# Relative attention: the row maxima are subtracted by GpSimd, and a slot's products are regrouped

### What is the reference?

```python
# b, s, d = 8, 512, 128; h = 16 heads of 8
content = jnp.einsum('bhik,bhjk->bhij', q, k) / scale
offsets = jnp.clip(idx[None, :] - idx[:, None], -w, w) + w          # w = 128
rp = jnp.einsum('bhik,rk->bhir', q, Wr) + br                        # bias of each query by distance
pos = jnp.take_along_axis(rp, offsets, axis=-1)                     # skewed into the score's layout
attn = jax.nn.softmax(content + pos, axis=-1)
out = jnp.einsum('bhij,bhjk->bhik', attn, v)
```

### Which lines change?

GpSimd subtracts `mx` from `t` in place, two slots before the turn. The three-part split, its turn, the copy of rows and the 3-row matmul are gone, with their tiles and semaphores. ScalarE copies both bias pairs (VectorE copied the second). TensorE's order in a slot is now both `R`, both `S`, miscellaneous, values, both `T`; it was `R S T` of the first pair, values, `R S T` of the second. The ring's order follows.

```diff
-    AHEAD, LEAD, BEHIND = 6, 3, 1
+    AHEAD, LEAD, SHIFT, BEHIND = 6, 3, 2, 1
...
-        for pair in range(2):
-            for kind, u in (("R", n + AHEAD), ("S", n + LEAD), ("T", n)):
+        for kind, u in (("R", n + AHEAD), ("S", n + LEAD), ("T", n)):
+            for pair in range(2):
                 if live(u):
                     ring[kind, u, pair] = len(ring)
...
# GpSimd
-                def row_parts(pair):
-                    a = pair % 2
-                    pool.wait_ge(max_done, 8 * pair + 8)
...
-                    link(pool.tensor_copy(z[0], mx[:, a]))
-                    link(pool.tensor_tensor(mr[:, a], mx[:, a], z[0], ALU.subtract))
-                    link(pool.tensor_copy(z[1], mr[:, a]))
-                    pool.tensor_tensor(z[2], mr[:, a], z[1], ALU.subtract).then_inc(rows_split, 1)
+                def shift(n):
+                    for g in range(4):
+                        pool.wait_ge(max_done, 4 * n + g + 1)
+                        pool.tensor_scalar(t[:, n % 4, g], t[:, n % 4, g], mx[:, n % 4, g:g + 1], None, ALU.subtract
+                                           ).then_inc(shifted, 1)
...
# TensorE
                 def turned(n, pair):
                     ps = room("T", n, pair)
-                    pe.wait_ge(max_done, 4 * n + 2 * pair + 2)
+                    pe.wait_ge(shifted, 4 * n + 2 * pair + 2)
                     for e in range(2):
                         for j in range(TILES):
-                            pe.matmul(ps[:, e, j * 128:(j + 1) * 128], t[:, n % 4, 2 * pair + e, j * 128:(j + 1) * 128],
-                                      ident[:], start=(j == 0), stop=False, is_transpose=True, skip_group_check=True)
-                    if pair == 0:
-                        pe.wait_ge(rows_ready, n // 2 + 1)
-                    for e in range(2):
-                        r = 32 * (2 * pair + e)
-                        ins = pe.matmul(ps[:, e].rearrange("p (j i) -> p j i", j=TILES), minus[r:r + 3],
-                                        mrow[r:r + 3, n // 2 % 2, n % 2].unsqueeze(1).to_broadcast([3, TILES, 128]),
-                                        start=False, stop=True, skip_group_check=True)
+                            ins = pe.transpose(ps[:, e, j * 128:(j + 1) * 128], t[:, n % 4, 2 * pair + e, j * 128:(j + 1) * 128],
+                                               ident[:])
                     ins.then_inc(turned_ready, 1)
...
-                    elif kind == "m":
-                        pe.wait_ge(rows_split, a + 1)
-                        for k in range(2):
-                            ins = pe.matmul(psX[:, k * 128:(k + 1) * 128], mz[:, a % 2, k].rearrange("p g r -> p (g r)"),
-                                            ident16[:], start=True, stop=True)
...
                 for n in range(FIRST, LAST):
-                    if live(n + AHEAD):
-                        biases_of(n + AHEAD, 0)
-                    if live(n + LEAD):
-                        scores(n + LEAD, 0)
-                    if live(n):
-                        turned(n, 0)
-                    if n % 2 and task(n):
+                    for pair in range(2):
+                        if live(n + AHEAD):
+                            biases_of(n + AHEAD, pair)
+                    for pair in range(2):
+                        if live(n + LEAD):
+                            scores(n + LEAD, pair)
+                    if task(n):
                         misc(n)
                     if live(n - BEHIND):
                         values(n - BEHIND)
-                    if live(n + AHEAD):
-                        biases_of(n + AHEAD, 1)
-                    if live(n + LEAD):
-                        scores(n + LEAD, 1)
-                    if live(n):
-                        turned(n, 1)
-                    if n % 2 == 0 and task(n):
-                        misc(n)
+                    for pair in range(2):
+                        if live(n):
+                            turned(n, pair)
...
# ScalarE
                 for n in range(FIRST, LAST):
                     if live(n + AHEAD):
-                        take_biases(n + AHEAD)
-                    if live(n):
-                        probabilities(n, 0)
-                    if n % 2 and task(n):
-                        rows(n)
+                        take_biases(n + AHEAD, 0)
+                        take_biases(n + AHEAD, 1)
+                    if task(n):
+                        misc(n)
                     if live(n - BEHIND) and (n - BEHIND) % 4 == 3:
                         gather(n - BEHIND)
                     if live(n):
+                        probabilities(n, 0)
                         probabilities(n, 1)
-                    if n % 2 == 0 and task(n):
-                        misc(n)
...
# VectorE
                 for n in range(FIRST, LAST):
                     if live(n + LEAD):
                         highest(n + LEAD, 0)
-                    if live(n + AHEAD):
-                        take_biases(n + AHEAD)
-                    if live(n + LEAD):
                         highest(n + LEAD, 1)
-                    if n % 2 == 0 and task(n):
+                    if task(n):
                         misc(n)
```

More of the change, by code:

```diff
@@ L3014, in task @@
         if n % 2:
-            pair = (n + 1) // 2
-            return ("m", pair) if 0 <= pair < NS // 2 else None
+            return None
         kind, b = EVEN.get(n % SLOTS), n // SLOTS
@@ L3041, in relative_attention @@
         ident = st.sb("ident", [128, 128])
-        ident16 = st.sb("ident16", [128, 128], BF16)
         wq = st.sb("wq", [128, 128])
@@ L3057, in relative_attention @@
         plus = st.sb("plus", [128, 128], BF16)
-        minus = st.sb("minus", [128, 128], BF16)
         xT = st.sb("xT", [128, T])
@@ L3072, in relative_attention @@
         t = st.sb("t", [128, 4, 4, T])
[L3073 to L3076, removed]
+        mx = st.sb("mx", [128, 4, 4])
         va = st.sb("va", [128, 2, TILES, WV])
@@ L3102, in relative_attention @@
         rel_ready = st.sem("rel_ready")
-        rel_taken_a = st.sem("rel_taken_a")
-        rel_taken_v = st.sem("rel_taken_v")
+        rel_taken = st.sem("rel_taken")
         rel_stored = [st.sem(f"rel_stored{j}") for j in range(4)]
@@ L3108, in relative_attention @@
         max_done = st.sem("max_done")
-        rows_split = st.sem("rows_split")
-        rows_ready = st.sem("rows_ready")
+        shifted = st.sem("shifted")
         turned_ready = st.sem("turned_ready")
@@ L3188, in store_biases @@
                     it = n % 4
-                    sp.wait_ge(rel_taken_a, n + 1)
-                    sp.wait_ge(rel_taken_v, n + 1)
+                    sp.wait_ge(rel_taken, 2 * n + 2)
                     if n >= 4:
@@ L3228, in _ @@
                 pool.memset(pos[:].rearrange("p a g t -> p (a g t)"), 0.0).then_inc(set_done, 1)
-                pool.memset(mz[:].rearrange("p a k g r -> p (a k g r)"), 0.0).then_inc(ones_ready, 1)
                 pool.memset(plus[:], 1.0).then_inc(ones_ready, 1)
-                pool.memset(minus[:], -1.0).then_inc(ones_ready, 1)
                 pool.memset(rest[:], 0.0).then_inc(pool_step, 1)
@@ L3280, in lay_out @@
                                        ).then_inc((laid_k if w else laid_q)[s].sem, 16)
-                def row_parts(pair):
-                    a = pair % 2
-                    pool.wait_ge(max_done, 8 * pair + 8)
-                    if pair >= 2:
-                        pool.wait_ge(misc_ready, misc_used["m", pair - 2] + 1)
-                    z = [mz[:, a, :, :, j] for j in range(3)]
-                    link(pool.tensor_copy(z[0], mx[:, a]))
-                    link(pool.tensor_tensor(mr[:, a], mx[:, a], z[0], ALU.subtract))
-                    link(pool.tensor_copy(z[1], mr[:, a]))
-                    pool.tensor_tensor(z[2], mr[:, a], z[1], ALU.subtract).then_inc(rows_split, 1)
+                def shift(n):
[3 more added lines that the diff above has]
+                                           ).then_inc(shifted, 1)
                 for n in range(FIRST, LAST):
                     i, b = n % SLOTS, n // SLOTS + 1
-                    if n % 2 and task(n):
-                        row_parts(task(n)[1])
+                    if live(n + SHIFT):
+                        shift(n + SHIFT)
                     if 0 <= b < NB:
@@ L3322, in _ @@
                 pe.wait_ge(const_in, 16 * NCN)
-                pe.wait_ge(ones_ready, 3)
+                pe.wait_ge(ones_ready, 1)
                 pe.wait_ge(weights_ready, 1)
@@ L3334, in room @@
                             pe.wait_ge(exp_done, 2 * u + half + 1)
-                        elif half == 0:
-                            pe.wait_ge(rel_taken_a, u + 1)
                         else:
-                            pe.wait_ge(rel_taken_v, u + 1)
+                            pe.wait_ge(rel_taken, 2 * u + half + 1)
                     return psR[x % RING]
@@ L3475, in _, with take_biases @@
```

(13 more changed lines are left out.)

### What did one profiled run look like?

One profiled execution on the slowest core, in us unless ns is written; L12 is line 12 of the kernel. 1 busy time (PEld: TensorE's weight loads), 2 busy tenths in 40 slices (PEclk: granted clock), 3 DMA queues, 4 the chain that ended last, 5 costly groups with the idle time before them and its releaser, 6 DMA issues. The chain is left out here.

```text
span 5141.8 us, 78397 instructions
## 1 busy us (share of the span) xinstructions
PE 3630.8 (71%) x26871; PEld 2271.8 (44%) x26910; DVE 2498.4 (49%) x6284; ACT 1689.8 (33%) x3293; POOL 1745.0 (34%) x2260
## 2 busy tenths in 40 slices
PE   7917999999887586389898486354535572888655
PEld 4904556666567364234343265252235350222234
DVE  4524335555543375544544365633343813777671
ACT  1703334444335121244444121232104110655411
POOL 4852112222158253433332144452026151211114
PEclk9956559988988697589999698667657655999855
DMA  4537558887644204122321302332033342111124
GB/s 146 81 78 213 162 166 244 254 241 223 193 123 51 69 11 132 43 67 53 75 54 39 84 9 90 97 88 65 0 105 63 93 96 81 56 62 60 61 81 96
DMA packets 476660, 515.10 MB, mean 100 GB/s; under 512 B 46166, under 2 KB 434076, under 8 KB 473948
## 3 DMA queue, kind: packets, MB, share of 16 engines
q1 hardware_dynamic: 397724, 432.65, 28.6%
q0 software_dynamic: 75104, 71.31, 7.7%
q10 hardware_dynamic: 3456, 6.29, 0.3%
HBM read 304.19 MB, written 236.21 MB: 105 GB/s over the span
## 5 line engine op out<-in xcount | busy, mean ns | idle before, releaser
L3489 ACT ACTIVATE a_pT<-a_psR 128x1024 f32<-128x1024 f32 x256 | 262.3, 1024 | 525.6 <-PE a_psR L3403 525.6
L3596 DVE CUSTOM_DVE_ANT_0 a_t<-a_psR,a_pos 128x512 f32<-128x512 f32 x512 | 332.3, 687 | 211.0 <-PE a_psR L3374 79.3
L1704 DVE TENSOR_REDUCE a_mx<-a_psR 128x2 f32<-128x1024 f32 x256 | 301.0, 1219 | 99.9 <-PE a_psR L1543 88.4
L3397 PE MATMUL a_psR<-a_ident,a_t 128*128 128x128 f32 x2048 | 339.2, 319 | 7.2 <-ACT a_pT L3489 6.0
L1635 ACT ACTIVATE a_pT<-a_psR 128x1024 f32<-128x1024 f32 x256 | 261.1, 1025 | 220.8 <-PE a_psR L1561 217.5
L3397 PEld LDWEIGHTS a_psR<-a_ident,a_t 128*128 128x128 f32 x2048 | 267.4, 162 | 102.0 <-issue 59.4
L3289 POOL CAST a_mz<-a_mx 128x8 bf16<-128x8 f32 x64 | 13.9, 218 | 755.1 <-DVE a_mx L3596 686.0
L4373 POOL DMA_INDIRECT X<-m_ys,m_xi x156 | 244.8, 1570 | 56.0 <-issue 44.6
L3605 DVE COPY a_rp<-a_psR 128x766 f32<-128x766 f32 (+1 forms) x128 | 113.7, 889 | 285.9 <-PE a_psR L3358 277.3
L1230 DVE TENSOR_REDUCE a_mx<-a_psR 128x1 f32<-128x512 f32 (+1 forms) x256 | 147.4, 618 | 169.2 <-PE a_psR L1012 168.6
L938 POOL TENSOR_SCALAR_AFFINE_SELECT a_pT<-a_pT 128x256 f32<-128x256 f32 (+1 forms) x192 | 104.4, 544 | 336.4 <-ACT a_pT L1117 330.6
(11 more groups left out here) (560 smaller groups left out, 9299.3 us busy)
## 6 DMA issues: line engine op xcount, KB each, us to landing
PR<-a_rp SPq DMA_DIRECT2D x96, 766.0 KB, 5.5
a_pos<-PR SPq DMA_DIRECT2D x64, 768.0 KB, 6.7
a_pos<-PR SPq DMA_DIRECT2D x64, 512.0 KB, 6.2
a_spreadi<-INV SPq DMA_DIRECT2D x32, 512.0 KB, 8.0
PR<-a_rp SPq DMA_DIRECT2D x32, 510.0 KB, 5.1
XS<-in_XS_fill_dram SPq DMA_DIRECT2D x6, 2574.0 KB, 13.4
m_xs<-XS SPq DMA_DIRECT2D x24, 528.0 KB, 5.5
r_wgu<-in_L_wgu_dram SPq DMA_DIRECT2D x64, 192.0 KB, 2.4
```

Source lines behind the costliest of these rows:

```text
L1704: v.tensor_reduce(mx[:, u // 4 % 2, u % 4, 2 * pair:2 * pair + 2], psR[x % RING][:], AX.X, ALU.max, negate=True).then_inc(max_done, 1)
L3397: pe.matmul(ps[:, e, j * 128:(j + 1) * 128], t[:, n % 4, 2 * pair + e, j * 128:(j + 1) * 128], ident[:], start=(j == 0), stop=False, is_tr ...
L3489: a_.activation(pT[:, n % PTB, 2 * pair:2 * pair + 2], psR[ring["T", n, pair] % RING][:], ACT.Exp).then_inc(exp_done, 1)
L3596: v.tensor_tensor_reduce(out=t[:, n % 4, g], in0=psR[ring["S", n, pair] % RING][:, e], in1=pos[:, it, g], scale=1.0, scalar=-3e38, op0=ALU ...
```

### What were the times without the change?

| | before |
|---|---|
| median of 3 executions | 5035.83 us (5035.33 to 5109.89) |
| the profiled execution: span | 5141.8 us |
| TensorE matmul busy, whole span | 3630.8 us (71%) |
| TensorE weight load busy | 2271.8 us (44%) |
| VectorE / ScalarE / GpSimd busy | 2498.4 / 1689.8 / 1745.0 us |
| DMA, mean over the span | 100 GB/s |
| stage of the change (turns of scores, first to last) | 425.3 to 1382.3 us |

### Did it help?

New time over old: 1.0128, so slower.

| | before | changed |
|---|---|---|
| median, lowest to highest | 5048.98 us (5035.33 to 5109.89, 4 executions) | 5123.05 us (5110.10 to 5124.58, 4 executions) |
| ratio | | 1.0128, 95% interval 1.0082 to 1.0174 |
| profiled execution: time / span | not in the times above / 5141.8 us | 5121.85 / 5120.2 us |
| stage, first to last turn | 425.3 to 1382.3: 957.0 us, 7.48 a slot | 426.8 to 1353.6: 926.8 us, 7.24 a slot |
| the rest of the span | 4184.8 us | 4193.4 us |

The changed kernel is about 1% slower. The one profiled execution of before is a long one, longer than all four of the timed ones, so its stage (957 us) must not be compared with the changed one's as it stands.

A forecast was written before the change was run, and what follows sets the result against it. The prediction took TensorE to bound the relative-attention stage, busy 842.6 of 870 us. Up to 1.35 us a slot saved, less 0.4 given back, left 0.95 times 128 slots, about 120 us: 4915 us, range 4860 to 4990.

The forecast's parts named there:

- the cost of the subtraction on GpSimd: Relative-attention stage: four 128x512 subtractions a slot, 2.5 us if priced like the cast, 4.6 us like a two-input operation.
- GpSimd's load: Subtractions plus at most 1.6 us of present work: 4.1 to 6.2 us a slot, below TensorE's pace or close to it.
- the pace to beat: Relative-attention stage before the change: 111 slots in 850 us, 7.66 us each, with TensorE as the limit.
- The way to be slower: GpSimd and VectorE disturb one another; subtractions of 1.8 us set 8.5 us a slot, about 5145 us; slower had chance 0.07.
- TensorE's savings: Removed matmuls, 0.90 and 0.15 us a slot, plus 0.3 for grouping: up to 1.35 us a slot, about 173 us.
- the 0.3 for the grouping: On TensorE, grouping 32-row products spares changes between them and 128-row work: 0.3 us a slot, an estimate.
- The DMA floor: In the stage, transfers alone need some 5.7 us a slot, from DMA engines 0.86 busy in slots of 6.6 us.
- its slack: At granted clock 0.97 the DMA transfers let a slot gain at most 0.9 us; at 0.65 it can gain all.
- The order's waits: Second product pair waits for a same-slot ScalarE copy, ScalarE takes both bias copies; with the DMA bound, 0.4 us a slot.

### Why was the prediction wrong?

**The main cause.** The change moved the limit of the stage from TensorE to GpSimd. A 128x512 subtraction of a per-partition scalar takes GpSimd 1.55 us; four of them and 1.20 us of other work are 7.4 us a slot, and GpSimd was busy for 740.5 of 750 us. So what TensorE saved could not shorten the slot. With the subtraction cut to half its columns the kernel took 4947 us, with it on VectorE 4956 us, with it on GpSimd in two-input form 4921 us; all three keep the new order of the products, and the changed kernel took 5123 and 5118 us.

**The step that failed** is the cost of the subtraction on GpSimd. The prediction said: "With one tensor input they should resemble the cast at 0.62 us, 2.5 a slot; like a two-input operation at 1.15 they would be 4.6". Those rows were a 128x512 cast and a subtraction of two tensors. It took the number of tensor inputs for the price and the dearer of the two rows for a bound. The scalar form, of which no 128x512 instance stood in the kernel before, lies above both: 6.2 us a slot in place of 2.5, 3.7 us more. GpSimd's load, given as 4.1 to 6.2 us a slot with at most 1.6 of other work, was 7.4 with 1.20.

**A second step failed: the pace to beat.** The prediction set GpSimd's load against slots of 7.66 us, read from one execution of 5142 us, but took its time off a median of 5036 us. Against 7.66 even 7.4 us would have been a gain, 0.3 us a slot or some 33 us in 128 slots. Outside this stage all eight profiled executions took 4185 to 4199 us; by that, an estimate, the kernel before spent about 6.7 us a slot when it took 5049 us, and 7.0 when it took 5089. The changed kernel's stage took 7.24 us a slot in both of its profiles. That is why the end is a loss and not a small gain.

**The way to be slower was named with the wrong mechanism.** The prediction's strongest way to be slower had GpSimd set the pace, through subtractions of 1.8 us stretched by VectorE, for 5145 us. The pace was indeed GpSimd's, but nothing stretched it: all 512 subtractions lie between 1552 and 1583 ns, though VectorE was busy for only 279 of 750 us, VectorE's reduction beside them kept its 687 ns, and the two-input form on the same tile took 1040 ns. The Trainium skill, "SBUF — State Buffer", section "Who interferes with whom", says that a VectorE instruction with at most one SBUF input and outside the 2-port modes does not contend with GpSimd; the reduction reads PSUM and one SBUF tile, and this trace agrees. The measured 1.3% lies within the 2% to which the prediction gave 0.27. The 0.66 for a gain above 2% was too much where the engine that took most of the new work was to run a form of instruction without a row of its own.

**TensorE's savings were there, but hidden.** The prediction took up to 1.35 us a slot off TensorE: 1.05 for matmuls that go, 0.3 for grouping the products. From 500 to 1250 us TensorE was busy for 6.25 us a slot in the changed kernel (619.1 us, 99 slots) at a clock of 0.83; the kernel before took 7.59 (729.1 us, 96 slots) at 0.79 and 6.97 (724.4 us, 104 slots) at 0.87, so about 7.3 in between, by an estimate. About 1.0 us is gone, as much as the removed matmuls. No row gave the 0.3 for the grouping. With the new order and the old subtraction the ratio was 0.9945, some 28 us or 0.2 us a slot net of the waits that the order brings. The idle time before the bias products' weight loads fell there from 45.1 us in 111 slots to 3.2 us in 104. In the changed kernel all of this came back as idle time: TensorE's busy share fell from 0.97 to 0.83. With GpSimd out of the way the stage shrank to 739 to 765 us, by 133 to 158 us against a second profile of the kernel before (897.6 us), at a clock of 0.97 or 0.96 against 0.88 (500 to 1150 us). With the two-input form GpSimd's load was 5.1 us a slot (565.1 us, 111 slots), inside the assumed range, and the kernel took 4921 us, near the 4915 that were forecast. That nearness is in part luck, since the kernel before itself took 5089 us beside that run and not 5036.

**The DMA floor was near the mark, its slack was not.** The prediction held that transfers alone need 5.7 us a slot, from a busy share of 0.86 in slots of 6.6 us. With the two-input subtraction the share reached 0.92, at 278 GB/s and 5.86 us a slot (500 to 1150 us), which by the same reckoning is 5.4 us. Whether DMA, TensorE's waits or GpSimd holds that kernel's pace was not tried.

**The order's waits were real and cheap.** The prediction gave back 0.4 us a slot for them and for the bound of the DMA. With half of the columns subtracted, the weight loads of the scores waited 120 us in 650 us for exponentials and bias copies, about 1.1 us a slot by its 109.5 slots (219 exponentials in that stretch), and that kernel was still the faster by 176 us. TensorE's matmuls were idle for only 50.3 of those 650 us (599.7 busy), so at least half of such waits overlapped matmuls already under way.

**The comparison itself.** The kernel before ran from 5032 to 5196 us, with medians of 5049, 5089 and 5125 us in three sets of executions, and two profiles put the difference into this stage: 957.0 us at a clock of 0.81, 897.6 us at 0.87. The changed kernel stayed within 5109 to 5128 us, which fits a stage held by GpSimd. Executed side by side it was 1% slower; beside the set of 5125 us, with which it was not executed, its own times would be no loss. Its profile shows a shorter stage (926.8 us) than the first profile of the kernel before, and yet its median is higher: one trace of a kernel that scatters is not its median. Why the clock of the kernel before varies from execution to execution stays open.

**The price beside other forms.** The Trainium skill, "GPSIMD Engine Reference", section 4.1 "Engine selection", calls one-input elementwise operations on this engine roughly line-rate and two-input ones about twice slower than VectorE. By that rule the subtraction should have been the cheap form. The cast (0.61 us for 128x512) fits it and the subtraction of a per-partition scalar does not: it has one tensor input and took 1.55 us, 3.2 times VectorE's 0.48 us and half as long again as the two-input form at 1.04. Section 3.1 of the same page of the Trainium skill gives 2.6 cycles per element for two inputs; at its 1.2 GHz that is an estimate of 1.11 us for 512 elements, near the 1.04 us measured with a broadcast second input and the 1.15 with two full ones.

### What carries over to other kernels?

Before an engine is given work in every slot, find its price for the very form of the instruction, not for one with as many inputs; without a row, add up the engine's load at a price above the dearest neighbour and see whether it would set the pace. Suspect first an engine that is busy for 98% of a stretch, as GpSimd was here, even where most of the waits name others, and test it by making its work cheaper alone. Take two profiles of a kernel whose times scatter before a slot's duration is taken from one of them.

### What did the runs show of the hardware?

- GpSimd, 128x512 f32 in place: subtraction of a per-partition scalar 1.554 us, the same with the scalar as a broadcast second tensor 1.040 us. At 128x256 the scalar form took 0.923 us, so doubling the columns adds 0.63 us.
- VectorE did the same in 0.480 us, but some instances took up to 1.385 us. In its timeline, in the kernel where VectorE subtracts, three subtractions from 623.80 us took 3.43 us, while GpSimd ran two two-input operations and a cast (first fence VectorE, second GpSimd):

```profile
617.72 1.67 DVE L3535 TENSOR_SCALAR a_t<-a_t,a_mx 128x512 f32<-128x512 f32 x4
...
623.80 3.43 DVE L3535 TENSOR_SCALAR a_t<-a_t,a_mx 128x512 f32<-128x512 f32 x3
```

```profile
623.68 1.22 POOL L3250 TENSOR_TENSOR a_rest<-a_whole,a_parts 128x512 f32<-128x512 f32 x1
624.96 0.69 POOL L3252 CAST a_parts<-a_rest 128x512 bf16<-128x512 f32 x1
625.72 1.21 POOL L3253 TENSOR_TENSOR a_parts<-a_rest,a_parts 128x512 bf16<-128x512 f32 x1
```

  Four took 1.67 us where GpSimd was idle. GpSimd's cast took 0.69 us there and its two-input operations 1.22, where the kernel before shows 0.61 and 1.15. The two engines did disturb one another, as the reduction and the subtraction in the changed kernel did not.
- TensorE's granted clock from 500 to 1150 us was 0.78 and 0.88 in two profiles of the kernel before, TensorE busy for 97% of the time in both; 0.91 with the new order and the old subtraction, busy for 90%; 0.83 in both profiles of the changed one, busy for 83 and 82%; and 0.96 to 0.97 in the three faster kernels, busy for 91 to 93%. What sets it was not tried.
